# Attention: transposed maxima in the idle accumulator bank, one more slot for probabilities, products with V three units behind

**Trace summary.** One profiled execution on the slowest core, in us unless ns is written; L12 is line 12 of the kernel. 1 busy time (PEld: TensorE's weight loads), 2 busy tenths in 40 slices (PEclk: granted clock), 3 DMA queues, 4 the chain that ended last, 5 costly groups with the idle time before them and its releaser, 6 DMA issues.

```text
span 366.7 us, 6972 instructions; the slowest of 8 cores (364.4 to 366.7 us)
## 1 busy us (share of the span) xinstructions
PE 327.2 (89%) x2941; PEld 177.1 (48%) x2941; DVE 245.7 (67%) x378; ACT 218.2 (59%) x271; POOL 209.1 (57%) x110
## 2 busy tenths in 40 slices
PE   0199999998999999999999999996889999999990
PEld 0134433443456556565656565543645445455540
DVE  2698558789666666676666464236877456899887
ACT  1272464357989898988899899044666222422562
POOL 2179704990699999999999999302610000212153
PEclk9999999999999999999999999999699999999997
DMA  7991592200012212130301100000000000000014
GB/s 181 309 338 56 138 311 67 59 1 0 2 29 60 55 36 61 28 84 6 89 2 31 31 2 2 2 0 0 2 0 2 1 1 2 0 2 0 2 63 166
DMA packets 8303, 20.34 MB, mean 55 GB/s; under 512 B 1616, under 2 KB 2000, under 8 KB 7632
## 3 DMA queue, kind: packets, MB, share of 16 engines
q1 hardware_dynamic: 8272, 19.90, 19.1%
HBM read 11.49 MB, written 2.10 MB: 37 GB/s over the span
## 4 chain that ended last, share of the span: by engine, by line
PE 43%; POOL 37%; DVE 12%; DMA 3%; ACT 3%; issue 2%; SPq 0%; POOLq 0%; DVEq 0%; ACTq 0%
POOL RP L912 36%; PE PS L299 9%; PE PS L300 9%; PE PS L301 9%; DMA xn<-in_xT 3%; PE PS L346 3%; PE PS L357 2%; PE PS L396 2%; PE PS L574 2%; DVE R L1159 1%; DVE ffn_sign L1054 1%; DVE R L1259 1%; PE PS L365 1%; PE PS L374 1%; DVE R L1262 1%
## 5 line engine op out<-in xcount | busy, mean ns | idle before, releaser
L912 POOL TENSOR_TENSOR RP<-RP 128x1024 f16<-128x1024 f32 x64 | 135.4, 2130 | 13.9 <-ACT RP L781 12.9
L1031 DVE TENSOR_REDUCE mx<-PS 128x1 f32<-128x1024 f32 x64 | 78.4, 1225 | 40.8 <-PE PS L396 40.3
L777 ACT ACTIVATE RP<-PS 128x1024 f32<-128x1024 f32 x64 | 65.5, 1024 | 13.5 <-POOL RP L912 6.3
L781 ACT ACTIVATE RP<-PS 128x1024 f16<-128x1024 f32 x64 | 65.2, 1019 | 0.0
L466 PEld LDWEIGHTS PS<-V,RP 128*128 128x128 f16 x512 | 47.1, 96 | 22.6 <-POOL RP L912 19.6
L466 PE MATMUL PS<-V,RP 128*128 128x65 f16 x512 | 54.5, 194 | 3.8 <-POOL RP L912 3.8
L468 PE MATMUL PS<-V,RP 128*128 128x64 f16 x512 | 54.4, 195 | 0.0
L470 PE MATMUL PS<-V,RP 128*128 128x65 f16 x512 | 54.1, 193 | 0.0
L468 PEld LDWEIGHTS PS<-V,RP 128*128 128x128 f16 x512 | 47.5, 97 | 3.1
L448 PE MATMUL PS<-R 128*128 128x512 f16 x128 | 48.5, 379 | 0.3 <-DVE R L1017 0.3
L449 PE MATMUL PS<-R 65*128 65x512 f16 x128 | 48.7, 380 | 0.0
(11 more groups left out here) (190 smaller groups left out, 653.4 us busy)
## 6 DMA issues: line engine op xcount, KB each, us to landing
R<-R SPq DMA_DIRECT2D x48, 128.0 KB, 2.4
R<-in_w SPq DMA_DIRECT2D x1, 2048.0 KB, 13.7
out<-R SPq DMA_DIRECT2D x8, 256.0 KB, 2.0
xn<-in_xT SPq DMA_DIRECT2D x3, 512.0 KB, 7.3
RP<-in_w_pairs SPq DMA_DIRECT2D x3, 512.0 KB, 12.1
RP<-in_w_v SPq DMA_DIRECT2D x1, 1024.0 KB, 11.6
R<-in_w_ffn SPq DMA_DIRECT2D x1, 1024.0 KB, 16.8
R<-in_w_out SPq DMA_DIRECT2D x1, 1024.0 KB, 17.9
```

The source lines that it names most:

```text
L777: nc.scalar.activation(P32[:, g % 2, :], pair_bank(g % 2), ACT.Exp, bias=LNPS, scale=0.125 / (WS * WS)).then_inc(p32, 1)
L781: nc.scalar.activation(Ph[:, g % 3, :], pair_bank(g % 2), ACT.Exp, bias=LNPS, scale=0.125 / (WS * WS)).then_inc(phi, 1)
L912: nc.gpsimd.tensor_tensor(Pl[:, g % 3, :], P32[:, g % 2, :], Ph[:, g % 3, :], ALU.subtract).then_inc(plo, 1)
L1031: vec.tensor_reduce(mx[:, h % 2, tt:tt + 1], PS[:, 6:8, :], AX.XY, ALU.max).then_inc(mx_red, 1)
```

**Old kernel.**

| | before |
|---|---|
| time, median of 3 runs | 369.44 us (369.27 to 369.55) |
| the profiled execution: time, span of its slowest core | 368.87 us, 366.7 us |
| spans of the 8 cores | 364.4 to 366.7 us |
| busy: PE, DVE, ACT, POOL | 327.2, 245.7, 218.2, 209.1 us |
| first and last start of GpSimd's subtraction (64 of them) | 94.6, 230.0 us |
| chain that ended last: PE, POOL, DVE | 43%, 37%, 12% of the span |

**Computes.**

```python
def _L0_conv_ref(x, gn1_scale, gn1_offset, w_qkv, b_qkv, w_out, b_out, gn2_scale, gn2_offset):
...
        x = group_norm_nchw(x, gn1_scale, gn1_offset)
        qkv = jnp.einsum('nchw,oc->nohw', x, w_qkv) + b_qkv[None, :, None, None]
        qkv = jnp.swapaxes(qkv.reshape(n, 3 * H, d, h * w), 2, 3)
        q, k, v = jnp.split(qkv, 3, axis=1)
        scale = d ** (-0.25)
        att = jax.nn.softmax(jnp.einsum('nhtd,nhsd->nhts', q * scale, k * scale), axis=3)
        y = jnp.einsum('nhts,nhsd->nhtd', att, v)
...
        out = jnp.einsum('nchw,oc->nohw', y, w_out) + b_out[None, :, None, None]
        out = group_norm_nchw(out, gn2_scale, gn2_offset)
        return (x + out).transpose(0, 2, 3, 1)
...
    # x: (8, 32, 32, 512) float32
    x = _L0_conv_ref(x, ...)
    t = _to_tokens(x)                       # (8, 1024, 512)
    t = t + _L1_attn_ref(_ln_t(t), ...)     # linear attention, 8 heads, 4 key/value heads
    t = t + _L1_ffn_ref(_ln_t(t), ...)      # binarised weight, quantised activation
    return _from_tokens(t, x)
```

**Change tried.** Four things are changed. The transposed maxima go to bank 0 for head 0 and to bank 5 for the other heads, where they went to bank 6, one of the two that MX writes; so MX no longer waits for MCOPY, while TR waits for Y to have freed bank 5, and AV waits for MCOPY before it writes bank 5 again. P32 gets a third slot and Ph and Pl a fourth, in the low half of the normalised input, which is no longer read by then. AV of unit g-3, where it was g-2, now stands behind SC of unit g, and behind MX in every unit; one more AV follows the loop. VectorE divides one unit later in its order. The computation, the number of operations and their sizes stay as they were.

```diff
--- before.py
+++ after.py
@@ -170,9 +170,9 @@
         Kf = R3[:, T:3 * T].rearrange("p (s t) -> p s t", t=T)
         fo = R3[:, T:5 * T].rearrange("p (s c) -> p s c", c=C)
 
-        P32 = RP[:, 0:2 * T].rearrange("p (s t) -> p s t", t=T)
-        Ph = f16v(RP, 2 * T, 3 * T).rearrange("p (s t) -> p s t", t=T)
-        Pl = f16v(RP, 2 * T + 3 * T // 2, 3 * T).rearrange("p (s t) -> p s t", t=T)
+        P32 = [RP[:, 0:T], RP[:, T:2 * T], xl[:, 0:2, :].rearrange("p c t -> p (c t)").bitcast(F32)]
+        Ph = [f16v(RP, 2 * T + s * T // 2, T) for s in range(3)] + [xl[:, 2, :]]
+        Pl = [f16v(RP, 2 * T + (3 + s) * T // 2, T) for s in range(3)] + [xl[:, 3, :]]
         hb = RP[:, 0:TT * C].rearrange("p (t c) -> p t c", c=C)
         Yf = RP[:, 0:CT * T].rearrange("p (f c t) -> p f c t", f=HF, c=CT)
         kvp = RP[:, CT * T:CT * T + TH]
@@ -189,6 +189,10 @@
         def acc(k):
 
             return PS[:, 4 + k % 2, 0:4 * YW].rearrange("p (t e) -> p t e", e=YW)
+
+        def tr_bank(h):
+
+            return 0 if h == 0 else 5
 
         def half(hf):
             return slice(hf * TH, (hf + 1) * TH)
@@ -386,8 +390,6 @@
                 h, tt = x // 8, x % 8
                 if tt == 0:
                     pe.wait_ge(k1q1[h % 3], 64 * (h // 3 + 1))
-                    if h > 0:
-                        pe.wait_ge(m_row, h)
                 if x == 0:
                     pe.wait_ge(qk_lo, 8)
                 else:
@@ -401,7 +403,9 @@
                 pe.wait_ge(mx_red, 8 * h + 8)
                 if h == 0:
                     pe.wait_ge(c_in, 16 * 4)
-                pe.transpose(PS[0:TT, 6, 0:P], mx[:, h % 2, :], ident[:]).then_inc(mt_ps, 1)
+                elif h > 1:
+                    pe.wait_ge(y_ok, 2 * h - 2)
+                pe.transpose(PS[0:TT, tr_bank(h), 0:P], mx[:, h % 2, :], ident[:]).then_inc(mt_ps, 1)
 
 
             for st in range(TT):
@@ -426,6 +430,7 @@
             pe.wait_ge(f_sum, 2)
             pe.wait_ge(v_lo, TT - 1)
             pe.matmul(PS[:, 4, 0:2], ones_mean[:], fstat[:, 0:2], start=True, stop=True).then_inc(f_mean, 1)
+            pe.wait_ge(m_row, 1)
             for p in range(8, 4 * PAIRS):
                 QK(p)
 
@@ -459,15 +464,17 @@
                         pe.wait_ge(sign_ok, 1)
                     if kp == 0 and g >= 8:
                         pe.wait_ge(y_ok, g // 4 - 1)
+                    if g % 8 == 4 and g // 8 < H - 1:
+                        pe.wait_ge(m_row, g // 8 + 2)
                 kt = 2 * kp + c
                 for q in range(4):
                     dst = acc(g // 4)[:, q, :]
                     a = slice(c * TH + q * P, c * TH + (q + 1) * P)
-                    pe.matmul(dst, Ph[:, g % 3, a], V[:, kt, h * VW:h * VW + YW],
+                    pe.matmul(dst, Ph[g % 4][:, a], V[:, kt, h * VW:h * VW + YW],
                               start=(kt == 0 and q == 0), stop=False, skip_group_check=True)
-                    pe.matmul(dst[:, 0:D], Ph[:, g % 3, a], V[:, kt, h * VW + YW:(h + 1) * VW],
+                    pe.matmul(dst[:, 0:D], Ph[g % 4][:, a], V[:, kt, h * VW + YW:(h + 1) * VW],
                               start=False, stop=False, skip_group_check=True)
-                    ins = pe.matmul(dst, Pl[:, g % 3, a], V[:, kt, h * VW:h * VW + YW],
+                    ins = pe.matmul(dst, Pl[g % 4][:, a], V[:, kt, h * VW:h * VW + YW],
                                     start=False, stop=(kt == TT - 1), skip_group_check=True)
                 if c == 1:
                     ins.then_inc(av_mm, 1)
@@ -492,13 +499,15 @@
 
                 if x % 8 == 0 and x // 8 <= H:
                     TR(x // 8 - 1)
-                for what in (("a0", "m", "a1") if x % 8 == 0 else ("m", "a0", "a1")):
-                    if what == "m" and x < UNITS:
-                        MX(x)
-                    if what[0] == "a" and g >= 2:
-                        AV(g - 2, int(what[1]))
+                if x < UNITS:
+                    MX(x)
+                if g >= 3:
+                    AV(g - 3, 0)
+                    AV(g - 3, 1)
                 if g in YT_AT:
                     YT(YT_AT[g])
+            AV(UNITS - 2, 0)
+            AV(UNITS - 2, 1)
 
 
             def OP(o, hf, cs):
@@ -772,13 +781,13 @@
                 if g == 0:
                     act.wait_ge(wpr_lo, PAIRS + 3)
                     act.wait_ge(wv_lo, 2)
-                if g >= 2:
-                    act.wait_ge(plo, g - 1)
-                nc.scalar.activation(P32[:, g % 2, :], pair_bank(g % 2), ACT.Exp, bias=LNPS,
+                if g >= 3:
+                    act.wait_ge(plo, g - 2)
+                nc.scalar.activation(P32[g % 3], pair_bank(g % 2), ACT.Exp, bias=LNPS,
                                      scale=0.125 / (WS * WS)).then_inc(p32, 1)
-                if g >= 3:
-                    act.wait_ge(av_mm, g - 2)
-                nc.scalar.activation(Ph[:, g % 3, :], pair_bank(g % 2), ACT.Exp, bias=LNPS,
+                if g >= 4:
+                    act.wait_ge(av_mm, g - 3)
+                nc.scalar.activation(Ph[g % 4], pair_bank(g % 2), ACT.Exp, bias=LNPS,
                                      scale=0.125 / (WS * WS)).then_inc(phi, 1)
             act.wait_ge(yt_mm, 8)
             affine(yTh[:, CT - 1, half(1)], PS[:, 6, :], bias=cols16[:, 8 + CT - 1:8 + CT]).then_inc(yt_hi, 1)
@@ -907,9 +916,9 @@
 
             for g in range(UNITS):
                 pool.wait_ge(phi, g + 1)
-                if g >= 3:
-                    pool.wait_ge(av_mm, g - 2)
-                nc.gpsimd.tensor_tensor(Pl[:, g % 3, :], P32[:, g % 2, :], Ph[:, g % 3, :], ALU.subtract).then_inc(plo, 1)
+                if g >= 4:
+                    pool.wait_ge(av_mm, g - 3)
+                nc.gpsimd.tensor_tensor(Pl[g % 4], P32[g % 3], Ph[g % 4], ALU.subtract).then_inc(plo, 1)
             power(gn[:, 3, 0:3], gn[:, 2, 0:3], g2_pow_in, 1, g2_pow)
 
             def residual(c, hf):
@@ -1032,7 +1041,7 @@
 
             def MCOPY(h):
                 dve.wait_ge(mt_ps, h + 1)
-                vec.tensor_scalar(mrow[:, h % 2, :], PS[0:TT, 6, 0:P], -1.0 / MROW, None, ALU.mult).then_inc(m_row, 1)
+                vec.tensor_scalar(mrow[:, h % 2, :], PS[0:TT, tr_bank(h), 0:P], -1.0 / MROW, None, ALU.mult).then_inc(m_row, 1)
 
             for st in range(TT):
                 for c in range(CT):
@@ -1081,14 +1090,14 @@
                 vec.scalar_tensor_tensor(out=yTl[:, c, half(hf)], in0=src, scalar=bias, in1=hi,
                                          op0=ALU.add, op1=ALU.subtract).then_inc(yt_lo, 1)
 
-            for g in range(UNITS + 2):
+            for g in range(UNITS + 3):
                 x = g + MX_AHEAD
                 if x % 8 == 0 and x // 8 <= H:
                     MCOPY(x // 8 - 1)
                 if x < UNITS:
                     RED(x)
-                if g >= 5 and g % 4 == 1:
-                    Y((g - 5) // 4)
+                if g >= 6 and g % 4 == 2:
+                    Y((g - 6) // 4)
                 if g in YT_AT:
                     yt_evac(YT_AT[g])
             yt_evac(7)
```

**Forecast.** GpSimd's subtraction was taken to bound the attention loop, at 2.15 us a unit. 63 units at 0.06 us less gave 3.8 us, less 0.8 us for TR, leaving 3.0 us and 366.4 us, range 365.0 to 368.9.

**Effect.** The edit saved 1.0% of the run time.

The changed kernel takes 365.43 us (median; 365.27 to 366.19), where the kernel before, timed beside it, takes 369.36 us (369.23 to 369.55). The ratio is 0.9897, 95% interval 0.988 to 0.9914: 1.0% faster. The profiled execution took 365.27 us, its slowest core's span is 363.3 us, against 368.87 and 366.7 us before.

A forecast was written before the change was run, and what follows sets the result against it.

The forecast's parts named there:

- GpSimd's own pace: Attention loop: GpSimd can start a subtraction every 2.09 us if the others keep up; the rest of 2.15 us is waiting.
- The strongest case against: Attention loop: 2.15 us is GpSimd's real pace, nothing won, later AV adds 0.74 us, 370.2 us; slower by over 0.2%: 0.05.
- the two P32 slots: Attention loop: ScalarE can't begin a unit before GpSimd finishes the one two back; part of the 0.06 us a unit.
- TensorE's place of the transposed maxima: Once a head, MX waits for TR and MCOPY, delaying GpSimd; part of the 0.06 us a unit.
- The step that was off in its mechanism: Head's start: TensorE's MX waits for TR and MCOPY; the change ends this and AV's hold at the newest subtraction.
- The term that was mis-sized: Attention loop: 0.8 us taken off the gain, an estimate, for starts where TensorE's TR still comes through.
- gross sum: First to last subtraction: 63 units at 0.06 us less each (2.15 less 2.09), 3.8 us.
- TensorE's margin: Attention loop: TensorE needs 2.04 us a unit plus a TR once a head, so it barely keeps up, margin 0.05 us.
- The end of the loop: Behind the loop: the output projection stands after the same AV as before, so nothing is given back.

**Why the prediction was right, and where its sum was off.**

**The cause.** The kernel is 1.0% faster (369.36 to 365.43 us, ratio 0.9897) because GpSimd, whose 64 subtractions set the length of the attention loop, now always has its next input ready. It starts a unit every 2.09 us where it started one every 2.15 us, and the loop from the first to the last subtraction shrank from 137.45 to 133.74 us, 3.71 us. Nothing else moved: the loop starts at the same time within the spread of the cores, and the rest of the span behind it is 134.6 and 134.7 us.

**GpSimd's own pace is 2.09 us, and 2.15 us was waiting.** The prediction read this from one pair of starts 2.09 us apart, though each subtraction is recorded as 2.13 us long. It holds: in the kernel after, the 63 distances between starts average 131.62 / 63 = 2.089 us. The strongest case against, that 2.09 us only made up for a late start before it, is refuted by the same number.

**Two causes, in the sizes that the runs give.** The prediction named the two P32 slots (the fp32 exponentials that ScalarE hands to GpSimd) and, once a head, TensorE's place of the transposed maxima. Moving the maxima alone, with their score product ahead of the products with V (AV) in every unit, took 1.49 us off the loop and left 2.12 us a unit, because with two slots ScalarE waits for GpSimd and GpSimd then waits for ScalarE. The third P32 slot alone took 0.95 us off and left the two late starts of each head. Both together took 3.24 us off, more than the sum of the two, because each alone leaves the other's wait in place. The fourth slot of halves and AV three units behind bring the last 0.47 us, and not where they were expected: on top of the other two they matter only at the end of the loop, where the transposes of the attention output (0.47 us each) stand between AV and the next scores. What a part is worth depends on which parts are there already. With the maxima in the old bank, the fourth slot and the later AV took off 1.93 us (136.50 to 134.57 us); with all slots in place the bank was worth 0.83 us (134.57 to 133.74 us).

**The step that was off in its mechanism.** The prediction said that TensorE paused at a head's start because the next product for the maxima waits for the transposition and the scaled copy of the last ones; that AV held TensorE at the newest subtraction it named as well, but not as the wait that ends last. The trace of the kernel before shows that copy done at 189.31 us, and the product starting at 189.63 us, 0.03 us behind the start of the AV product in front of it. What cost time was the order that had been chosen to cover the copy: half an AV ahead of the product, which waited for the newest subtraction until 189.25 us, and then a late reduction for which the next product waited until 191.54 us. The separate bank lets the product go first, and that removes both. The predicted wait comes out once AV no longer waits: with the old bank and order kept, and all the slots added, the copy ended last (171.11 us, the product 0.10 us later and 0.24 us behind the start of the AV product in front of it), one start in each of five heads stayed late (up to 2.28 us instead of 2.09), and the loop took 134.57 us. So the bank is what makes the better order possible without that wait, but bank and order were never run apart, and how the 1.49 us divide between them stays open.

**The term that was mis-sized.** The prediction's gross sum was 63 units at 0.06 us, 3.8 us; measured are 3.71 us in the loop and 3.9 us in the time (the 0.2 us between the two lie outside the loop, and no cause was found for them). From it 0.8 us were taken off for starts at which the transposition of the maxima would still come through, because TensorE's margin was put at 0.05 us a unit. Nothing of this came: no start is late in the kernel after, and of the 1.0 us by which the predicted 366.4 us is too high, 0.8 us are this term. The margin of 0.05 us a unit was read rightly (2.09 less 2.04), but it adds up to 0.4 us over a head, and the transposition takes 0.11 us of that once, so 0.3 us are left: in the kernel after TensorE goes from one transposition to the next in 16.43 us, and GpSimd takes 16.72 us for the same eight units. With a matmul of 0.21 us more in each head the kernel took 365.5 us and its loop 133.70 us, so there was still room; with 0.85 us more the loop took 137.04 us, 3.3 us more, which is the 0.55 us beyond the margin in each of six heads. The 0.8 us are, as it happens, what the old bank would have cost with all slots in place (134.57 against 133.74 us).

**The end of the loop.** That the later AV gives nothing back behind the loop holds. The last AV still follows the last subtraction as before, and the reciprocal behind it starts 5.6 us after that subtraction's start in both traces (230.0 to 235.58 us, 226.49 to 232.14 us).

**How the pace compares.** The Trainium skill's page "GPSIMD Engine Reference", § 3.1, puts a `tensor_tensor` add of 2048 fp32 elements at 4497 ns and calls its rate the floor of the read port with two inputs. Half of that, an estimate from this page of the Trainium skill, is 2.25 us for 1024 elements; this case's traces show 2.13 us recorded and 2.09 us from start to start, with one input in fp32 and one in fp16, so the measured pace is 7% better. The Trainium skill's page "Perfetto Trace Analysis", in its summary of the profiler window per engine type, says that a record of ScalarE or VectorE ends with the acknowledged write. ScalarE's rows agree with that as far as they go: its records are 1.02 us long and follow each other after 0.92 us (189.28 and 190.20 us in the kernel before).

**What to carry to other kernels.**

A bounding engine that shows as 98% busy can still be waiting. Look at the distances between its starts, not at its busy share: where the smallest distance that recurs is shorter than the mean, the difference times the count is the most that better buffering can bring, here 63 x 0.059 = 3.7 us, of which only 2.1 us showed as idle time. When two engines hand slots to each other, work out the time of the round over its slots (4.24 us over two slots is 2.12 us a unit) before adding one. Where several waits take turns, removing one shows the next, so measure the parts together as well as one by one: here 1.49 and 0.95 us alone were 3.24 us together. And compare a pause with the neighbour's margin over the whole period in which it comes once, not with the margin of one unit.

**What was not expected of the hardware.**

GpSimd's consecutive subtractions overlap in the records: 2.13 us long, 2.09 us from start to start, when the input of the next is ready in time. When it is ready just late enough that no idle time shows, the distance is 2.15 us. So up to 0.06 us a unit was lost with next to no idle time shown. Every late start also gives up the 0.04 us of overlap, whatever idle time it shows beside that; over the loop the overlap given up is 1.63 of the 3.71 us. Nor is the length of a record the pace: in the run with the new bank and the third P32 slot, the subtraction after one with a record of 2.21 us began 2.08 us behind it (204.23 and 206.31 us).
